# Value products of two context attentions, issued for two units at a time

## The chip, the cores and the metric

The kernel runs on one core of one Trainium2 chip. The metric is the device time of the whole program in microseconds (us), the median of several runs. The change touches two of the program's eight stages.

## The reference, cut to what matters

Eight layers act in turn on `x` of 4 batches x 512 tokens x 128 features. The first attention of layer 1 and the one of layer 3 look from these tokens at a context of 77 tokens, with 16 heads of 8 features:

```python
def _L1_xattn_ref(q, kv, mem, w_q, w_kv, w_concat):
    ...
    attn_score = jnp.einsum('bhid,bjd->bhij', qh, k) / np.sqrt(D_HEAD)
    attn_prob = jax.nn.softmax(attn_score, axis=-1)
    out = jnp.einsum('bhij,bjd->bhid', attn_prob, v)
    out = out.transpose(0, 2, 1, 3).reshape(B, L, D)
    return out @ w_concat
...
x = x + jnp.tanh(g_xattn[1]) * _L1_xattn_ref(_layernorm(x, axis=-1), ctx_1024, ctx_1024, ...)
...
x = x + jnp.tanh(g_xattn[3]) * _L3_xattn_ref(_layernorm(x, axis=-1), ctx_1024, ctx_1024, mask_Bx1xSxS2_bk1, ...)
```

In layer 1 keys and values are the same for all heads. Layer 3 has its own keys and values for each head, biases, and a mask that is added to the scores.

## The kernel before, in words

One function, `context_attention`, writes both stages; tile names begin with `l1x` or `l3x`. Its main part works in units. A unit is 128 tokens of one batch for a group of 4 heads (`R = 4`). Four units (`NT`) are all tokens of a batch for one group, and with 4 batches x 4 groups a stage has 64 units. Eight units (`U`) are a turn of the loop. The first and the last turn are written out with constant waits; the six between them are a loop on each engine, in which a wait compares a semaphore with a register (the helper `hold`, line 56).

For each unit, by line of the profile:

- TensorE, L984, `scores`: one product of 128 x 128 weights (`q_place`) with 308 columns (4 heads x 77 keys), into PSUM bank `u % 4`. An fp32 product of this kind is recorded as two MATMUL instructions, here called its two passes.
- VectorE, L1071 and L1080, `row_max` and `shift`: the maximum of each row is taken and subtracted. With the mask, `add_mask` (L1063) comes first.
- ScalarE, L1032, `exponentials`: the exponential, into `probs`.
- TensorE, L992, `turn_probs`: four transposes, one a head, of 128 columns each, into PSUM bank `4 + u % 2`.
- ScalarE, L1038, `copy_probs`: the turned probabilities (77 x 512) go to one of two places of `probsT`.
- TensorE, L1003, `sums`: the value products. Each of the 4 heads has a weight tile of 77 x 32 (`v_place`: the 8 value columns, and ones, whose product is the sum by which the result is divided later). The heads lie side by side in the array's columns (`tile_position=(0, r * 32)`), so the four run at the same time. In two passes each they are 8 LDWEIGHTS and 8 MATMULs a unit, of 128 columns, written to 128 columns of bank `6 + j`.
- Once in four units the bank is copied to `outT` (L943), by VectorE in l1x and by ScalarE in l3x, and GpSimd fills `q_place` (L964) and `v_place` (L966) anew.

The order on TensorE is written by hand in `body` (L1010 to L1018): the transposes of unit u, the scores of unit u + 4, the value products of unit u - 1. ScalarE takes the exponential of u + 1, then the copy of u. VectorE works 3 units ahead (2 for the maximum and the shift of l3x). No DMA is issued here.

Of the kernel before, what the change touches and what calls it, by code (L numbers as in the profile page):

```python
# [19 lines left out]
P = 128  # L20
B = 4
SEQ = 512
NT = SEQ // P
CTX = 77
# [800 lines left out]
def context_attention(k, name, wq, wk, wv, wo, gate, shared_values, q_bias=None, k_bias=None, v_bias=None, o_bias=None,  # L825
# [17 lines left out]
    with ExitStack() as ctx:  # L843
        def sb(n, shape, dt=F32):
            return k.sb(f"{name}_{n}", shape, dt, ctx)
# [1 line left out]
        qT, kT, keys = sb("qT", [P, B * SEQ]), sb("kT", [P, B, CTX]), sb("keys", [P, B, H, CTX])  # L847
        values = sb("values", [CTX, N, R, D])
        q_place, v_place = sb("q_place", [P, GT, SEQ]), sb("v_place", [CTX, GT, R, 32])
        shifted, probs, probsT = sb("shifted", [P, 4, R, CTX]), sb("probs", [P, PLACES, R, CTX]), sb("probsT", [CTX, 2, R * P])  # L850
        neg_max, outT = sb("neg_max", [P, 4, R]), sb("outT", [P, N, SEQ])
        masked = sb("masked", [P, B * NT, CTX]) if mask is not None else None
        heads_out, heads_outT = k.XN, XNT
# [84 lines left out]
                step(turn + 1, u - U)  # L938

        def copy_out(eng, copy, turn, j):  # L940
            hold(eng, summed, U + turn * U + (j + 1) * NT)
            out = outT[:, bass.ds(turn * GT + j, 1), :].rearrange("p o n -> p (o n)")
            copy(out, O(j)).then_inc(out_copied, 1)  # L943

# [8 lines left out]
        with nc.Block(no_gpsimd_drain=True) as block:  # L953
            @block.gpsimd
            def _(pool):


                pool.sem_inc(scored, U)
                pool.sem_inc(summed, U)
                with pool.Fori(0, TURNS) as turn:  # L960
                    for j in range(GT):

                        hold(pool, scored, turn * U + (j + 1) * NT)
                        nc.gpsimd.tensor_copy(q_place[:, j, :], qT[:, bass.ds(turn * GT // G * SEQ, SEQ)]).then_inc(placed, 1)  # L964
                        hold(pool, summed, turn * U + (j + 1) * NT)
                        nc.gpsimd.tensor_copy(v_place[:, j, :, 0:D],  # L966
                                              values[:, bass.ds(turn * GT + j, 1)].rearrange("s o r d -> s (o r) d")).then_inc(placed, 1)

            @block.tensor
            def _(pe):  # L970

                pe.sem_inc(shift_ready, 4)
                pe.sem_inc(copied, 2)
                pe.sem_inc(out_copied, GT)

                def scores(turn, u):
                    j, i = u // NT, u % NT
                    if i == 0:

                        hold(pe, placed, (turn * GT + j) * 2 + 1)  # L980

                    hold(pe, shift_ready, turn * U + u + 1)
                    mine = keys[:].rearrange("p b h s -> p (b h s)")[:, bass.ds((turn * GT + j) * (R * CTX), R * CTX)]
                    nc.tensor.matmul(ps[:, u % 4, 0:R * CTX], q_place[:, j, i * P:(i + 1) * P],  # L984
                                     mine, start=True, stop=True).then_inc(scored, 1)

                def turn_probs(turn, u):
                    hold(pe, expd, 4 + turn * U + u + 1)

                    hold(pe, copied, turn * U + u + 1)  # L990
                    for r in range(R):
                        ins = nc.tensor.transpose(PT(u)[:, r * P:(r + 1) * P], probs[:, u % PLACES, r, :], k.ident[:])  # L992
                    ins.then_inc(turned, 1)

                def sums(turn, u):
                    j, i = u // NT, u % NT
                    hold(pe, copied, 2 + turn * U + u + 1)
                    if i == 0:

                        hold(pe, placed, (turn * GT + j) * 2 + 2)  # L1000
                        hold(pe, out_copied, turn * GT + j + 1)
                    for r in range(R):
                        ins = nc.tensor.matmul(O(j)[r * 32:(r + 1) * 32, i * P:(i + 1) * P], v_place[:, j, r, :],  # L1003
                                               probsT[:, u % 2, r * P:(r + 1) * P], start=True, stop=True, tile_position=(0, r * 32))
                    ins.then_inc(summed, 1)

                for u in range(AHEAD):
                    scores(0, u)

                def body(turn, first, last):  # L1010
                    for u in range(U):
                        turn_probs(turn, u)
                        ahead(scores, turn, u + AHEAD, last)
                        if u >= 1:
                            sums(turn, u - 1)
                        elif not first:
                            sums(turn - 1, U - 1)
                    if last:  # L1018
                        sums(turn, U - 1)

                turns(pe, body)

            @block.scalar
            def _(act):

                act.sem_inc(turned, PLACES)

                def exponentials(turn, u):
                    hold(act, shift_ready, 4 + turn * U + u + 1)

                    hold(act, turned, turn * U + u + 1)
                    nc.scalar.activation(probs[:, u % PLACES], shifted[:, u % 4], ACT.Exp).then_inc(expd, 1)  # L1032

                def copy_probs(turn, u):
                    hold(act, turned, PLACES + turn * U + u + 1)

                    hold(act, summed, U - 2 + turn * U + u + 1)
                    nc.scalar.copy(probsT[:, u % 2, :], PT(u)).then_inc(copied, 1)  # L1038

                exponentials(0, 0)  # L1040

                def body(turn, first, last):
                    for u in range(U):
                        ahead(exponentials, turn, u + 1, last)
                        copy_probs(turn, u)
                        if mask is not None:
                            copies_out(act, nc.scalar.copy, turn, u, first, last)

                turns(act, body)

            @block.vector
            def _(dve):

                dve.sem_inc(expd, 4)

                def add_mask(turn, u):
                    n = turn * U + u
                    hold(dve, scored, U + n + 1)

                    hold(dve, expd, n + 1)  # L1060

                    tile = masked[:].rearrange("p (b i) s -> p b i s", b=B)[:, bass.ds(turn * GT // G, 1), u % NT, :]
                    nc.vector.tensor_tensor(shifted[:, u % 4], S(u), tile.broadcast_to([P, R, CTX]), ALU.add).then_inc(mask_added, 1)  # L1063

                def row_max(turn, u):
                    n = turn * U + u
                    if mask is None:
                        hold(dve, scored, U + n + 1)
                    else:
                        hold(dve, mask_added, n + 1)  # L1070
                    nc.vector.tensor_reduce(neg_max[:, u % 4], S(u) if mask is None else shifted[:, u % 4], AX.X, ALU.max,  # L1071
                                            negate=True).then_inc(maxed, 1)

                def shift(turn, u):
                    n = turn * U + u
                    hold(dve, maxed, n + 1)

                    hold(dve, expd, n + 1)
                    mine, m = shifted[:, u % 4], neg_max[:, u % 4]
                    nc.vector.tensor_tensor(mine, S(u) if mask is None else mine, m.unsqueeze(2).broadcast_to([P, R, CTX]),  # L1080
                                            ALU.add).then_inc(shift_ready, 1)


                def body(turn, first, last):
                    for u in range(U):
                        if mask is None:
                            ahead(row_max, turn, u + 3, last)
                            ahead(shift, turn, u + 3, last)
                            copies_out(dve, nc.vector.tensor_copy, turn, u, first, last)
                        else:  # L1090
                            ahead(row_max, turn, u + 2, last)
                            ahead(add_mask, turn, u + 3, last)
                            ahead(shift, turn, u + 2, last)

                if mask is None:
                    for u in range(3):
                        row_max(0, u)
                        shift(0, u)
                else:
                    add_mask(0, 0)  # L1100
                    for u in range(2):
                        row_max(0, u)
                        add_mask(0, u + 1)
                        shift(0, u)
                turns(dve, body)
# [1583 lines left out]
```

## Time and profile before

| | |
|---|---|
| median of 3 runs | 2083.19 us (2082.04 to 2083.95) |
| the profiled execution | 2076.07 us |
| its span, first to last instruction | 2074.2 us |
| TensorE MATMULs, busy | 1798.6 us (87%), 13820 instructions |
| weight loads | 1321.4 us (64%) |
| VectorE / ScalarE / GpSimd busy | 1283.9 (62%) / 1041.9 (50%) / 690.5 us (33%) |
| mean granted clock of TensorE | 0.930 of full speed |
| value products (L1003) of l1x | from 280.4 to 370.3 us of the span |
| value products (L1003) of l3x | from 1547.6 to 1637.5 us of the span |

The two stages' main parts are thus about 97 us each of 2074. The busy share of TensorE counts a MATMUL from its start to its modelled end, and MATMULs overlap; what one costs is better read as the distance from its start to the start of what follows it. The two decimals of a time line are 0.01 us.

### The profile page before, as it was taken

Reading aid. Unit: us, or ns where it says so; the run is one execution under the profiler, and the core shown is the slowest. Engines: PE = TensorE matmul, PEld = TensorE weight load, DVE = VectorE, ACT = ScalarE, POOL = GpSimd, SP = SyncE. Lnnn points to the kernel's source line nnn. Section 1 sums busy time; section 2 is a strip of 40 time slices with the busy share of each in tenths; the row PEclk is TensorE's granted clock in tenths of the full one; section 3 lists DMA queues with packets and bytes.
Section 4 is the critical chain, followed back from the end, with each engine's and each line's share of the span. In section 5 each row is a group of like instructions: output and inputs, shape, how many; then the busy total and the mean of one; then the engine's idle time right before and its main releaser. Section 6 shows DMA issues by size and latency. Waiting matters only on the chain. (4 is left out here: it accounts for less than half of the span.)

```text
span 2074.2 us, 45383 instructions
## 1 busy us (share of the span) xinstructions
PE 1798.6 (87%) x13820; PEld 1321.4 (64%) x13820; DVE 1283.9 (62%) x2907; ACT 1041.9 (50%) x2161; POOL 690.5 (33%) x648
## 2 busy tenths in 40 slices
PE   5679899788999997998999999899769879999654
PEld 3557655688888884886787588588645533333554
DVE  5633467528898876664665666566478767775432
ACT  4133346236666656554654655555327426666222
POOL 2000011027777753452352254235111031110065
PEclk9879989889999998999999999999879969999767
DMA  2300000000000000000000000000030000000022
GB/s 74 137 1 0 0 1 0 1 1 1 1 1 1 1 1 1 2 1 3 2 1 2 2 2 1 2 2 1 1 111 1 1 1 1 1 1 1 1 60 60
DMA packets 18809, 25.10 MB, mean 12 GB/s; under 512 B 2043, under 2 KB 15807, under 8 KB 17855
## 3 DMA queue, kind: packets, MB, share of 16 engines
q1 hardware_dynamic: 17599, 20.66, 2.9%
q0 software_dynamic: 1024, 2.10, 0.4%
q8 instruction: 100, 1.64, 0.3%
q14 instruction: 86, 0.70, 0.1%
HBM read 17.64 MB, written 5.11 MB: 11 GB/s over the span
## 5 line engine op out<-in xcount | busy, mean ns | idle before, releaser
L1961 DVE TENSOR_REDUCE l2x_neg_max<-ps 128x1 f32<-128x589 f32 x256 | 195.7, 766 | 169.2 <-PE ps L1771 166.7
L1350 POOL TENSOR_TENSOR l1f_sums<-l1f_sim 128x2048 f32<-128x2048 f32 x64 | 238.3, 3735 | 104.7 <-DVE l1f_chosen L1499 88.9
L1383 PE MATMUL ps<-l1f_diagonal,l1f_chosen 128*128 128x128 f32 x2048 | 239.5, 277 | 24.6 <-DVE l1f_chosen L1499 15.3
L1383 PEld LDWEIGHTS ps<-l1f_diagonal,l1f_chosen 128*128 128x128 f32 x2048 | 234.5, 193 | 35.5 <-DVE l1f_chosen L1499 18.1
L1799 PE MATMUL ps<-ident,product_keys 128*128 128x128 f32 (+1 forms) x1280 | 200.6, 280 | 6.0 <-DVE l2x_probsT L1967 3.6
L1911 ACT COPY l2x_probsT<-ps 128x256 f32<-128x256 f32 x256 | 95.7, 374 | 217.4 <-PE ps L1799 216.3
L1903 ACT ACTIVATE product_keys<-ps,l2x_neg_max 128x589 f32<-128x589 f32 x256 | 194.4, 759 | 7.4 <-DVE l2x_neg_max L1961 4.1
L1696 POOL TENSOR_TENSOR l2x_q_low<-early_experts,l2x_q_high 64x512 fp32r<-64x512 f32 x128 | 162.6, 1270 | 91.9 <-ACT l2x_q_high L1877 66.7
L2525 DVE TENSOR_REDUCE l3f_neg_max<-ps 128x2 f32<-128x1024 f32 x128 | 153.8, 1223 | 62.6 <-PE ps L2410 59.1
L1499 DVE SCALAR_TENSOR_TENSOR l1f_chosen<-l1f_sums,l1f_top,ps 128x1024 f32<-128x1024 f32 x128 | 157.5, 1272 | 33.5 <-ACT ps L1447 32.7
L1816 PE MATMUL ps<-l2x_probsT,product_keys 128*64 128x128 f32 (+1 forms) x2560 | 168.2, 277 | 6.3 <-ACT l2x_probsT L1911 3.4
L1447 ACT ACTIVATE ps<-l1f_sums,l1f_neg_max 128x1024 f32<-128x1024 f32 x128 | 141.6, 1117 | 48.0 <-DVE l1f_chosen L1499 47.4
L1799 PEld LDWEIGHTS ps<-ident,product_keys 128*128 128x128 f32 (+1 forms) x1280 | 136.1, 144 | 37.5 <-issue 27.2
L2434 PE MATMUL ps<-l3f_q_place,l3f_k_place 32*128 32x512 f32 x512 | 147.1, 640 | 12.6 <-DVE l3f_neg_max L2525 12.5
L1816 PEld LDWEIGHTS ps<-l2x_probsT,product_keys 128*64 128x64 f32 (+1 forms) x2560 | 138.4, 137 | 28.5 <-issue 28.5
L2410 PE MATMUL ps<-l3f_k_place,l3f_q_place 32*128 32x512 f32 x512 | 150.6, 675 | 2.3 <-DVE l3f_neg_max L2525 1.4
L1967 DVE COPY l2x_probsT<-ps 128x384 f32<-128x384 f32 x256 | 139.9, 548 | 8.7 <-PE ps L1799 8.7
L1771 PE MATMUL ps<-l2x_k_stack,l2x_q_high 128*128 (+2 forms) x512 | 135.4, 345 | 6.3 <-ACT product_keys L1903 6.3
L1771 PE MATMUL ps<-l2x_k_stack,l2x_q_low 128*128 (+2 forms) x512 | 130.1, 335 | 0.0
L2434 PEld LDWEIGHTS ps<-l3f_q_place,l3f_k_place 32*128 32x128 f32 x512 | 52.2, 186 | 94.2 <-DVE l3f_neg_max L2525 49.6
L1713 POOL COPY product_keys<-l2x_inverse 128x512 f32<-128x512 f32 x32 | 19.6, 612 | 272.3 <-DVE l2x_inverse L1972 272.3
L1771 PEld LDWEIGHTS ps<-l2x_k_stack,l2x_q_high 128*128 128x128 f32 x512 | 77.2, 190 | 26.0 <-issue 25.8
(435 smaller groups left out, 3428.3 us busy)
## 6 DMA issues: line engine op xcount, KB each, us to landing
early_experts<-in_l0f_w SPq DMA_DIRECT2D x2, 1024.0 KB
early_experts<-in_l3f_w SPq DMA_DIRECT2D x1, 2048.0 KB, 7.6
product_keys<-in_l3f_w SPq DMA_DIRECT2D x1, 2048.0 KB, 12.7
sorted_rows<-zeros SPq DMA_DIRECT2D x1, 1472.0 KB, 16.6
l3m_rows<-sorted_rows SPq DMA_DIRECT2D x4, 320.0 KB, 4.3
product_keys<-in_l1f_wq SPq DMA_DIRECT2D x1, 1024.0 KB, 7.6
product_keys<-in_l1f_wqT SPq DMA_DIRECT2D x1, 1024.0 KB, 9.1
sorted_y<-l3m_y SPq DMA_DIRECT2D x2, 512.0 KB, 3.2
```

What stands on the lines that cost most here:

```text
L1350: nc.gpsimd.tensor_tensor(sums[:, n % SUM_SLOTS].rearrange("p h (i j) -> p h i j", i=K), sim[:, t % 2, h:h + 2, :].unsqueeze(3).broadcast_ ...
L1383: ins = nc.tensor.matmul(TURNED[:, c * P:(c + 1) * P], chosen[:, n % CHOSEN_SLOTS, h % 2, c * P:(c + 1) * P], diagonal[:, t % 2, h, :], st ...
L1499: nc.vector.scalar_tensor_tensor(out=chosen[:, q % CHOSEN_SLOTS, h % 2, :], in0=sums[:, q % SUM_SLOTS, h % 2, :], scalar=top[:, t % 2, h, ...
L1696: nc.gpsimd.tensor_tensor(q_low[c:y, hp % 2, j, :], qT[a:z, hp, :], q_high[a:z, hp % 2, j, :].bitcast(F32), ALU.subtract).then_inc(q_place ...
L1771: ins = nc.tensor.matmul(S(u, keys), q[:, pair, j, i * P:(i + 1) * P], k_stack[:, (turn * 2 + pair) * 2 + j, keys], start=(part == 0), sto ...
L1799: ins = nc.tensor.transpose(ps[0:rows, piece_bank(part, u), at:at + P], probs[:, u % 2, c * P:c * P + rows], k.ident[:])
L1816: ins = nc.tensor.matmul(ps[j * D:(j + 1) * D, 6, i * P:(i + 1) * P], v_place[0:n, pair, c, j * D:(j + 1) * D], probsT[0:n, duo % 2, j, c, ...
L1903: nc.scalar.activation(probs[:, u % 2, :], S(u), ACT.Exp, bias=neg_max[:, u % 2:u % 2 + 1], accum_out=total[:, pair, i, j:j + 1]).then_inc ...
L1961: nc.vector.tensor_reduce(neg_max[:, u % 2:u % 2 + 1], S(u), AX.X, ALU.max, negate=True).then_inc(maxed, 1)
L2410: nc.tensor.matmul(ps[:, S_BANK[r], :], q_place[rows_of(r), n % SLOTS, i * P:(i + 1) * P], k_place[rows_of(r), n % SLOTS, :], start=True, ...
L2434: nc.tensor.matmul(ps[:, bank, :], k_place[rows_of(r), n % SLOTS, c * P:(c + 1) * P], q_place[rows_of(r), n % SLOTS, :], start=True, stop= ...
L2525: nc.vector.tensor_reduce(out, ps[:, 2 * half:2 * half + 2, :], AX.X, ALU.max, negate=True).then_inc(*maxed.up())
```

## The change

The value products are issued once for two neighbouring units, with 256 columns a head where there were two sets with 128.

```diff
-        shifted, probs, probsT = sb("shifted", [P, 4, R, CTX]), sb("probs", [P, PLACES, R, CTX]), sb("probsT", [CTX, 2, R * P])
+        shifted, probs, probsT = sb("shifted", [P, 4, R, CTX]), sb("probs", [P, PLACES, R, CTX]), sb("probsT", [CTX, 2, R, 2, P])
...
-                def sums(turn, u):
-                    j, i = u // NT, u % NT
-                    hold(pe, copied, 2 + turn * U + u + 1)
+                def sums(turn, duo):
+                    j, i = duo // (NT // 2), duo % (NT // 2)
+                    hold(pe, copied, 2 + turn * U + 2 * duo + 2)
...
-                        ins = nc.tensor.matmul(O(j)[r * 32:(r + 1) * 32, i * P:(i + 1) * P], v_place[:, j, r, :],
-                                               probsT[:, u % 2, r * P:(r + 1) * P], start=True, stop=True, tile_position=(0, r * 32))
+                        ins = nc.tensor.matmul(O(j)[r * 32:(r + 1) * 32, i * 2 * P:(i + 1) * 2 * P], v_place[:, j, r, :],
+                                               probsT[:, duo % 2, r].rearrange("s j n -> s (j n)"), start=True, stop=True,
+                                               tile_position=(0, r * 32))
...
                         turn_probs(turn, u)
                         ahead(scores, turn, u + AHEAD, last)
-                        if u >= 1:
-                            sums(turn, u - 1)
-                        elif not first:
-                            sums(turn - 1, U - 1)
+                        if u >= 2 and u % 2 == 0:
+                            sums(turn, u // 2 - 1)
+                        elif u == 0 and not first:
+                            sums(turn - 1, U // 2 - 1)
...
-                    hold(act, summed, U - 2 + turn * U + u + 1)
-                    nc.scalar.copy(probsT[:, u % 2, :], PT(u)).then_inc(copied, 1)
+                    hold(act, summed, U // 2 - 1 + turn * (U // 2) + u // 2)
+                    nc.scalar.copy(probsT[:, u // 2 % 2, :, u % 2, :], PT(u).rearrange("s (r n) -> s r n", r=R)).then_inc(copied, 1)
```

`probsT` holds four units where it held two: two pairs, and within a pair the columns of one head lie next to each other. A copy therefore writes four runs of 128 elements with gaps, where it wrote 512 in a row. All waits on `summed` count pairs now; the bank copies (L943) and GpSimd's `v_place` wait for the same products as before.

TensorE in the loop of l1x, before: each unit's transposes (L992) and scores (L984) are followed by value products (L1003) of 128 columns.

```order
L1003 MATMUL ps<-l1x_probsT,l1x_v_place 32x128 x4
L56 REGISTER_ALU
L992 MATMUL ps<-ident,l1x_probs 77x128 x4
L984 MATMUL ps<-l1x_keys,l1x_q_place 128x308
L56 REGISTER_ALU
L1003 MATMUL ps<-l1x_probsT,l1x_v_place 32x128 x4
```

The same place in the changed kernel:

```order
L1003 MATMUL ps<-l1x_probsT,l1x_v_place 32x256 x4
L56 REGISTER_ALU x2
L992 MATMUL ps<-ident,l1x_probs 77x128 x4
L984 MATMUL ps<-l1x_keys,l1x_q_place 128x308
L56 REGISTER_ALU x2
L992 MATMUL ps<-ident,l1x_probs 77x128 x4
L984 MATMUL ps<-l1x_keys,l1x_q_place 128x308
L56 REGISTER_ALU
L56 ISA
L1003 MATMUL ps<-l1x_probsT,l1x_v_place 32x256 x4
```

One set of value products now stands between two pairs of transposes and scores; in every second unit the transposes follow the scores at once.

The end of l1x on TensorE, before, where no scores are left:

```order
L984 MATMUL ps<-l1x_keys,l1x_q_place 128x308
L1003 MATMUL ps<-l1x_probsT,l1x_v_place 32x128 x4
L992 MATMUL ps<-ident,l1x_probs 77x128 x4
L1003 MATMUL ps<-l1x_probsT,l1x_v_place 32x128 x4
L992 MATMUL ps<-ident,l1x_probs 77x128 x4
L1003 MATMUL ps<-l1x_probsT,l1x_v_place 32x128 x8
```

and in the changed kernel:

```order
L984 MATMUL ps<-l1x_keys,l1x_q_place 128x308
L992 MATMUL ps<-ident,l1x_probs 77x128 x4
L1003 MATMUL ps<-l1x_probsT,l1x_v_place 32x256 x4
L992 MATMUL ps<-ident,l1x_probs 77x128 x8
L1003 MATMUL ps<-l1x_probsT,l1x_v_place 32x256 x4
L992 MATMUL ps<-ident,l1x_probs 77x128 x4
L1003 MATMUL ps<-l1x_probsT,l1x_v_place 32x256 x4
```

Three of the 32 sets of 256 columns come after the last scores, and the very last one holds 256 columns where it held 128.

## Rows read from the trace of the kernel before

**Rows 1.** Windows: length, then busy of PE, PEld, DVE, ACT, POOL; granted clock, DMA
```profile
289.70:360.00 70.30, 70.30 (x672) 40.79 (x672) 52.05 (x109) 45.30 (x97) 9.59 (x24) 1.00 0.00 1
1557.00:1628.00 71.00, 71.00 (x677) 41.40 (x677) 62.90 (x147) 51.72 (x109) 9.60 (x24) 1.00 0.00 1
```
**Rows 2.** Timeline in l1x's loop: start, duration, engine, line, operation, [idle before]
```profile
318.60 0.42 PE L1003 MATMUL ps<-l1x_probsT,l1x_v_place 77*32 77x128 f32 x8
...
318.96 0.66 PE L992 MATMUL ps<-ident,l1x_probs 128*77 128x128 f32 x4
...
319.46 0.68 PE L984 MATMUL ps<-l1x_keys,l1x_q_place 128*128 x2
319.83 0.58 ACT L1038 COPY l1x_probsT<-ps 77x512 f32<-77x512 f32 x1 [0.53 <-PE ps L992]
...
320.07 0.43 PE L1003 MATMUL ps<-l1x_probsT,l1x_v_place 77*32 77x128 f32 x8
...
321.54 0.42 PE L1003 MATMUL ps<-l1x_probsT,l1x_v_place 77*32 77x128 f32 x8
```
**Rows 3.** Timeline at l1x's start, where scores and transposes follow each other directly
```profile
278.84 0.68 PE L984 MATMUL ps<-l1x_keys,l1x_q_place 128*128 128x308 f32 x2
279.37 0.60 PE L992 MATMUL ps<-ident,l1x_probs 128*77 128x128 f32 x4
279.80 0.68 PE L984 MATMUL ps<-l1x_keys,l1x_q_place 128*128 128x308 f32 x2
```
**Rows 4.** Timeline of TensorE in the last stage: value products of 512 columns
```profile
1732.73 1.06 PE L2457 MATMUL ps<-XNT,l3f_v_place 128*32 128x512 f32 x8
1733.61 1.90 PE L2457 MATMUL ps<-perceiver,l3f_v_place 128*32 128x512 f32 x16
1735.33 1.04 PE L2457 MATMUL ps<-l3f_late_probs,l3f_v_place 128*32 128x512 f32 x8
```
**Rows 5.** Timeline at the end of l1x, after the last scores
```profile
365.96 0.66 PE L992 MATMUL ps<-ident,l1x_probs 128*77 128x128 f32 x4
...
366.66 0.58 ACT L1038 COPY l1x_probsT<-ps 77x512 f32<-77x512 f32 x1 [0.53 <-PE ps L992]
...
367.14 0.46 ACT L1032 ACTIVATE l1x_probs<-l1x_shifted 128x308 f32<-128x308 f32 x1
...
368.09 0.46 ACT L1032 ACTIVATE l1x_probs<-l1x_shifted 128x308 f32<-128x308 f32 x1
...
368.80 0.66 PE L992 MATMUL ps<-ident,l1x_probs 128*77 128x128 f32 x4
...
369.50 0.58 ACT L1038 COPY l1x_probsT<-ps 77x512 f32<-77x512 f32 x1 [0.37 <-PE ps L992]
...
370.14 0.42 PE L1003 MATMUL ps<-l1x_probsT,l1x_v_place 77*32 77x128 f32 x8 [0.32 <-ACT l1x_probsT L1038]
370.63 0.69 DVE L943 COPY l1x_outT<-ps 128x512 f32<-128x512 f32 x1 [2.89 <-PE ps L1003]
```
**Rows 6.** Timeline of VectorE at l3x's start, back to back
```profile
1546.27 0.47 DVE L1063 TENSOR_TENSOR l3x_shifted<-ps,l3x_masked 128x308 f32<-128x308 f32 x1
...
1547.42 0.47 DVE L1063 TENSOR_TENSOR l3x_shifted<-ps,l3x_masked 128x308 f32<-128x308 f32 x1
```
**Rows 7.** Timeline in l3x's loop: VectorE beside a GpSimd copy
```profile
1587.77 0.48 DVE L1063 TENSOR_TENSOR l3x_shifted<-ps,l3x_masked 128x308 f32<-128x308 f32 x1 [0.39 <-PE ps L984]
...
1588.13 0.61 POOL L964 COPY l3x_q_place<-l3x_qT 128x512 f32 x1
...
1588.16 0.91 DVE L1080 TENSOR_TENSOR l3x_shifted<-l3x_shifted,l3x_neg_max 128x308 f32<-128x308 f32 x1
...
1589.38 0.46 DVE L1063 TENSOR_TENSOR l3x_shifted<-ps,l3x_masked 128x308 f32<-128x308 f32 x1
```
**Rows 8.** Groups of ScalarE by line and shape: xcount | busy us, mean ns | idle before
```profile
L1886 ACT CAST l2x_k_stack<-ps 64x308 fp32r<-64x308 f32 x16 | 6.6, 412 | 0.1
L463 ACT COPY l0x_ckT<-ps 128x308 f32<-128x308 f32 x1 | 0.4, 416 | 0.8 <-PE ps L446 0.8
```

More of the change, by code:

```diff
@@ L940, in copy_out @@
         def copy_out(eng, copy, turn, j):
-            hold(eng, summed, U + turn * U + (j + 1) * NT)
+            hold(eng, summed, U // 2 + turn * (U // 2) + (j + 1) * (NT // 2))
             out = outT[:, bass.ds(turn * GT + j, 1), :].rearrange("p o n -> p (o n)")
@@ L958, in _ @@
                 pool.sem_inc(scored, U)
-                pool.sem_inc(summed, U)
+                pool.sem_inc(summed, U // 2)
                 with pool.Fori(0, TURNS) as turn:
@@ L964, in _ @@
                         nc.gpsimd.tensor_copy(q_place[:, j, :], qT[:, bass.ds(turn * GT // G * SEQ, SEQ)]).then_inc(placed, 1)
-                        hold(pool, summed, turn * U + (j + 1) * NT)
+                        hold(pool, summed, turn * (U // 2) + (j + 1) * (NT // 2))
                         nc.gpsimd.tensor_copy(v_place[:, j, :, 0:D],
@@ L1013, in body @@
                         ahead(scores, turn, u + AHEAD, last)
-                        if u >= 1:
-                            sums(turn, u - 1)
-                        elif not first:
-                            sums(turn - 1, U - 1)
+                        if u >= 2 and u % 2 == 0:
+                            sums(turn, u // 2 - 1)
+                        elif u == 0 and not first:
+                            sums(turn - 1, U // 2 - 1)
                     if last:
-                        sums(turn, U - 1)
+                        sums(turn, U // 2 - 1)
                 turns(pe, body)
```

## The prediction, made before the changed kernel was run

> **What bounds the kernel now.** Only the two context attentions change, so I read their stretches. The first view is busy time in windows. In both loops TensorE has an instruction running the whole time (70.30 of 70.30 us in l1x, 71.00 of 71.00 in l3x), at a granted clock of 1.00, the 2.4 GHz level, while ScalarE has 45.30 and 51.72 and VectorE 52.05 and 62.90 us [rows 1]. So TensorE's order sets the time, and VectorE of l3x is the next.
>
> Busy time does not tell what a step costs, since MATMULs overlap; distances between starts in the timeline do. In the loop [rows 2]: value products at 318.60, transposes at 318.96, scores at 319.46, value products at 320.07 and again at 321.54. A unit is 1.47 us: 0.36 for the products, 0.50 for the transposes, 0.61 for the scores. At the start of l1x the order that the change makes for every second unit already stands once [rows 3]: scores at 278.84, transposes at 279.37, scores at 279.80. Here scores take 0.53 and transposes 0.43, together 0.96 us. So putting one set of value products into the stream costs 1.47 - 0.96 = **0.51 us**, of which its own slot is 0.36; the other 0.15 are lost on either side: 0.08 between the scores and the products, 0.07 in the transposes behind.
>
> What do 256 columns cost? The last stage has the same kind of product, four heads side by side, with 512 columns [rows 4]: the row of x16 (four passes of four heads) starts at 1733.61 and the next at 1735.33, 0.43 us a pass, or 0.107 us for 128 columns. Two passes of 128 are 0.215 of the slot of 0.36, so some 0.145 of it do not depend on the columns. With 256 columns both passes together grow by 0.215 us.
>
> **The change part by part.** *In the steady stream*, one set for a pair costs 0.51 + 0.215 = 0.725 us where two cost 1.02: 0.295 us less a pair, and a unit takes 1.32 us on average instead of 1.47. Up to the transposes of unit 60, the last to be preceded by scores, there are 59 sets before and 29 now: 59 x 0.51 = 30.1 against 29 x 0.725 = 21.0, that is **-9.1 us** a stage.
>
> *The end* gets longer. After the last scores ScalarE sets the pace. From the transposes of unit 60 at 365.96 to the last bank copy at 370.63 it is 4.67 us [rows 5]. Now, with 0 at those transposes: the copy follows at 0.70 (365.96 to 366.66), the next exponential 0.48 behind (366.66 to 367.14). The transposes of 61 wait for the set of the pair (58, 59) and start at 0.59 + 0.57 = 1.16, with the slot 0.36 + 0.215 = 0.57; copy of 61 at 1.86, exponential of 63 at 2.34, transposes of 63 0.71 later (368.09 to 368.80) at 3.05; copy at 3.75, last products 0.64 behind (369.50 to 370.14) at 4.39, bank copy after 0.49 + 0.215 at 5.10. That is **+0.43 us** a stage.
>
> *The start of l3x*: its first transposes wait for exponentials that VectorE delivers 1.15 us apart (1546.27 to 1547.42, [rows 6]), not for TensorE, so one direct unit costs 1.15 instead of 0.96: **+0.2 us**, once.
>
> *The copy with gaps* (77 x 512 as four runs of 128): the trace has no such copy of this size. The nearest is L1886, which puts 308 elements into l2x's key stack as four runs of 77 with gaps, in 412 ns, while L463 copies 308 in one run in 416 ns [rows 8]. I take zero. A bound from above is double the 0.58 us, if gaps cost what nothing here shows; that end is a rival below.
>
> *The wait of a pair for its second copy* is the place where cover shrinks. In the loop the transposes start at 318.96, their copy runs from 319.83 to 320.41, and their products start at 321.54 [rows 2]: a reserve of 1.13 us. Now the products of the second unit come after one unit in between, not after another set too: 0.50 + 0.53 + 0.43 + 0.61 = 2.07 us behind its transposes instead of 2.58. The reserve falls to 0.62 us. In the loops some of it goes to waits taken one by one against registers (order rows above). I take zero. Behind this wait the next transposes are queued, and behind them everything. From below the cost is zero, since the copy can't be needed later than now; above it would be 0.1 us a pair for each 0.1 us by which the copy and those waits exceed 2.07.
>
> *Moved, at no cost:* waits of ScalarE on `summed` ask for a pair two pairs back, issued before the transposes that the copy needs anyway; with 1.32 us a unit ScalarE, which takes 0.95 between exponentials (367.14 to 368.09, [rows 5]), has 0.37 left. The bank copies and GpSimd's `v_place` wait for the last set of a group, which keeps its place in the order. GpSimd's queue holds nothing else. Weight loads of the products are halved; they lie beside MATMULs and are in the slot already.
>
> **The sum**, against the profiled execution's span: 2074.2 - 2 x (9.1 - 0.43) + 0.2 = 2057.1 us, **17.1 us** less. What lies around the span (2076.07 for the execution) and the 7.1 us to the median stay: 2083.19 - 17.1 = **2066.1 us**.
>
> **A rule of the skill against these rows.** The row shows time in proportion to the columns: 0.43 us a pass of 512, 0.107 for 128 [rows 4]. The Trainium skill, page TensorE: Matmul & The Clock Gate, section Back-to-back issue gap, gives 81 ns a matmul at 128 columns and 131 ns at 512 in a stream with weight loads, 1.6 times for four times the columns. By that an estimate for 256 columns is 1.2 passes of 128, and a pair would gain about 0.47 us instead of 0.295.
>
> **The rivals.** *A. VectorE or the chain behind it holds l3x back, or the direct order costs more in a loop* (22%). In l3x VectorE does three operations a unit: back to back 1.15 us [rows 6]; once in four units GpSimd's copy of `q_place` at 1588.13 meets one, which takes 0.91 us, and the unit is 1.61 (1587.77 to 1589.38, [rows 7]). Four units are 3 x 1.15 + 1.61 = 5.06 of 5.28 us that TensorE will take. That is 4% of room; its busy time over the 48.3 units of the window is 1.30 a unit [rows 1], 2%. If the alternation of 0.96 and 1.68 us between scores spoils it, l3x keeps half its gain (2070.5) or none (2074.8). The other way into this band: rows 3 are from the turn with constant waits. If in the loops transposes behind scores lose the 0.15 us a unit after all, a pair gains 0.145 us: 2 x (29 x 0.145 - 0.43) = 7.5 us, 2075.6. Against it: the waits before the transposes are then long satisfied. For the band: 2070 to 2076.
>
> *B. The copy with gaps makes ScalarE the bound* (4%): the case of slower. If it took 1.16 us, ScalarE would need 0.95 + 0.58 = 1.53 a unit, over TensorE's old 1.47, and 120 units would take 0.06 more each: 2083.19 + 7 = 2090. It decides from a copy of 0.58 + (1.47 - 0.95) = 1.10 us on; below 0.95 us nothing is lost. Rows 8 speak against it.
>
> *C. The columns cost less than they do in rows 4* (4%): a pass of 256 like one of 128 would give a pair at 0.51, 2 x (30 x 0.51 - 0.2) = 30 us less, 2053. By the ratio of the Trainium skill's page TensorE: Matmul & The Clock Gate, section Back-to-back issue gap, an estimate is 2056.
>
> *D. Nothing measurable comes of it* (5%): the pair's products wait for the second copy by 0.27 us (17.1 us over 64 pairs); 2083. For it: only 0.62 us of reserve. Against it: copies of l1x and l3x all take 0.58.
>
> **The numbers.** The forecast has 65%, with its own range 2063 to 2069 (0.03 us a pair either way is 2 us; repeated runs spread by 2). The range of 8 in 10 takes in most of A: **2062.5 to 2075**. About 0.2%, 4.2 us, is what a measurement can tell from no change. Faster by more than that (under 2079.0): the forecast, A and C, 0.91. Within: D, 0.05. Slower: B, 0.04.
>
> **What would show it.** In the loops: 256 MATMULs of L1003 a stage, a distance of 2.64 us between sets, 0.57 from a set to the transposes, 0.53 and 0.43 in the unit without products. TensorE without idle time. The copy at 0.58 us. l3x as long as l1x to 0.5 us from first to last product (each 89.9 before, from 280.4 to 370.3 and 1547.6 to 1637.5; about 80 after). A wait of the weight loads of L1003 on ScalarE's copy, or a distance over 2.7 us in l3x alone, would prove it wrong.

## The result, and the profile after

The changed kernel takes 2067.96 us, the median of 5 runs (2064.88 to 2068.64), against 2082.04 us of the kernel before (5 runs, 2075.72 to 2083.95): a ratio of 0.9939, with a 95% interval of 0.9918 to 0.996, so 8 to 17 us less. The same two kernels in a later comparison gave 2066.84 against 2079.5 us, 0.994 (0.9924 to 0.9956). Forecast were 2066.1 us and a gain of 17.1; measured were gains of 14.1 and 12.7.

**Windows** in the loops of l1x and l3x, as in [rows 1] (length, busy of PE, PEld, DVE, ACT and POOL, granted clock, DMA), of after:

```profile
289.70:354.00 64.30, 64.30 (x492) 39.43 (x490) 51.31 (x111) 46.23 (x99) 9.61 (x24) 1.00 0.00 1
1549.00:1614.00 65.00, 65.00 (x491) 39.37 (x489) 58.64 (x147) 52.91 (x111) 11.40 (x24) 1.00 0.00 0
```

TensorE is still without a gap, at the same granted clock. It also still sets the pace, but ScalarE has gone from 64% to 72% of the window in l1x (46.23 of 64.30) and from 73% to 81% in l3x (52.91 of 65.00): the same work in less time. VectorE is busier than ScalarE in both, 80% in l1x (51.31 of 64.30) and 90% in l3x (58.64 of 65.00), so by busy shares alone it would be the one to suspect in l3x.

**Timeline** of TensorE in l1x's loop, which answers to [rows 2] (start, duration, engine, line, operation):

```profile
319.31 0.64 PE L1003 MATMUL ps<-l1x_probsT,l1x_v_place 77*32 77x256 f32 x8
319.88 0.66 PE L992 MATMUL ps<-ident,l1x_probs 128*77 128x128 f32 x4
320.38 0.68 PE L984 MATMUL ps<-l1x_keys,l1x_q_place 128*128 x2
320.90 0.60 PE L992 MATMUL ps<-ident,l1x_probs 128*77 128x128 f32 x4
321.34 0.69 PE L984 MATMUL ps<-l1x_keys,l1x_q_place 128*128 x2
321.95 0.64 PE L1003 MATMUL ps<-l1x_probsT,l1x_v_place 77*32 77x256 f32 x8
```

From start to start: products 0.57, transposes 0.50, scores 0.52, transposes 0.44, scores 0.61. A pair takes 2.64 us, where two units took 2.94.

**One line's instructions**, after: first the value products (durations in ns as least, median and greatest, then first and last start), then what ended TensorE's idle time before them (us, times).

```profile
L1003 PE MATMUL ps<-l1x_probsT,l1x_v_place x256: 379/392/404, 285.0 to 365.1; 77*32 77x256 f32 x128
...
its engine sat idle before it (us, times) until:
...
ACT l1x_probsT L1039: 1.9, 3
ACT l3x_probsT L1039: 1.9, 3
```

There are 256 MATMULs a stage, in l3x too. The three waits on the copy are two sets, both after the last scores: weight loads and MATMULs are counted apart, and the last set, at 364.83, waits with both. In the loop no set waits for its copy. The next view is ScalarE's copy, which now writes with gaps:

```profile
L1039 ACT COPY l1x_probsT<-ps x64: 568/581/582, 282.5 to 364.2; 77x512 f32<-77x512 f32 x64
```

The contiguous one took 582 ns. These gaps cost nothing.

**The end of l1x**, timeline of after, answering to [rows 5]:

```profile
360.50 0.60 PE L992 MATMUL ps<-ident,l1x_probs 128*77 128x128 f32 x4
...
364.20 0.58 ACT L1039 COPY l1x_probsT<-ps 77x512 f32<-77x512 f32 x1 [0.49 <-PE ps L992]
...
364.83 0.64 PE L1003 MATMUL ps<-l1x_probsT,l1x_v_place 77*32 77x256 f32 x8 [0.67 <-ACT l1x_probsT L1039]
365.54 0.69 DVE L943 COPY l1x_outT<-ps 128x512 f32<-128x512 f32 x1 [3.11 <-PE ps L1003]
```

From the transposes of unit 60 (360.50) to the last bank copy (365.54) it is 5.04 us, where 5.10 were worked out and 4.67 were before.

**Where the time went.** I take three lengths out of the traces: for each attention the time from its first scores to its last bank copy, with the distances of its sets of value products up to the last scores (28 in a stage with pairs), and what is left of the span for the rest of the program.

| kernel | span | l1x | sets apart in l1x | l3x | sets apart in l3x | rest |
|---|---|---|---|---|---|---|
| before | 2074.2 | 96.78 | 1.47 | 96.96 | 1.47 | 1880.5 |
| before_again | 2079.6 | 96.77 | 1.47 | 97.11 | 1.47 | 1885.7 |
| after | 2066.0 | 88.06 | 2.64 x28 | 90.11 | 2.64 x17, 2.69 to 2.75 x11 | 1887.8 |
| after_again | 2065.2 | 88.06 | 2.64 x28 | 89.49 | 2.64 x17, 2.69 to 2.89 x11 | 1887.7 |

l1x is 8.72 us shorter, in each pair of profiles. l3x is 6.85 shorter in the first pair and 7.62 in the second; some of its sets come late. The rest, whose code is the same, is 7.3 us longer in the first pair and 2.0 in the second. That is why the span went down by only 8.2 us from before to after: the profiled execution of before was a quick one (2076.07 us where the median is 2082 to 2083). So spans of single executions can't be compared here to a few us; the stages' own lengths can.

All 11 late sets of each profile stand in the six turns that are a loop. The distances in the first and the last turn, which are written out with constant waits, are those of l1x, though ScalarE makes its bank copies there too.

**The late sets of l3x**, timeline of after in its loop:

```profile
1576.20 0.64 PE L1003 MATMUL ps<-l3x_probsT,l3x_v_place 77*32 77x256 f32 x8
...
1576.44 0.58 ACT L943 COPY l3x_outT<-ps 128x512 f32 x1
...
1576.92 0.47 ACT L1033 ACTIVATE l3x_probs<-l3x_shifted 128x308 f32<-128x308 f32 x1
...
1577.27 0.69 PE L984 MATMUL ps<-l3x_keys,l3x_q_place 128*128 x2
...
1577.60 0.55 PEld L992 LDWEIGHTS ps<-ident,l3x_probs 128*77 128x77 f32 x4
1577.79 0.60 PE L992 MATMUL ps<-ident,l3x_probs 128*77 128x128 f32 x4
...
1578.18 0.30 PEld L984 LDWEIGHTS ps<-l3x_keys,l3x_q_place 128*128 128x128 f32 x2
...
1578.23 0.74 PE L984 MATMUL ps<-l3x_keys,l3x_q_place 128*128 x2
...
1578.90 0.64 PE L1003 MATMUL ps<-l3x_probsT,l3x_v_place 77*32 77x256 f32 x8
```

The sets are 2.70 us apart (1576.20 to 1578.90). In l3x ScalarE also copies the finished bank of sums out. That copy (1576.44) stands ahead of an exponential, which starts 0.48 behind it and ends at 1577.39. The transposes that need it start on time (0.52 behind the scores), but their first weights were loaded only shortly before, the weights of the next scores come at 1578.18, and those scores take 0.74 instead of 0.68 us. That the bank copy is the cause is so far only read from the order; `banks_moved` below tries it.

### The profile page after: what moved, and what is told of

Its sections match the earlier page's. It is cut to its first block and busy times, and to the rows that moved or that the text cites. A ratio compares the mean times of both kernels' runs of the same rounds, so it can differ in the third digit from the quotient of the medians.

```text
span 2066.0 us, 44373 instructions
## 1 busy us (share of the span) xinstructions
PE 1791.0 (87%) x13308; PEld 1324.3 (64%) x13308; DVE 1277.8 (62%) x2907; ACT 1042.3 (50%) x2161; POOL 692.7 (34%) x648
## 3 DMA queue, kind: packets, MB, share of 16 engines
HBM read 17.64 MB, written 5.11 MB: 11 GB/s over the span
## 6 DMA issues: line engine op xcount, KB each, us to landing
product_keys<-in_l3f_w SPq DMA_DIRECT2D x1, 2048.0 KB, 12.6
```

## The experiments

**Both kernels once more**, as the measure of what an execution can differ by.

> The kernel before, unchanged, as a control. Theory 1 (the difference of the two profiled executions outside l1x and l3x, +7.4 us, is spread between executions of the same code): the starts of the stages move against the first profile of before by as much again, some us in l0x, l1f or l2x, while the sets of value products in l1x and l3x stand 1.47 us apart as before and take 89.7 us from the first to the last. Theory 2 (the change itself slows the other stages, by its code or its tiles' places): the stages stand within 0.5 us of the first profile of before. Ratio 1.000 either way.

> The changed kernel, unchanged, with more rounds. If the gain is that of the two stages (8.7 + 6.9 = 15.6 us of 2082), the ratio is 0.9925, give or take 0.001. If the other stages are slowed by the change (+7.4 us), it is 0.996. In the trace the sets of l1x stand 2.64 us apart again; those of l3x alternate between 2.64, 2.69 and 2.75.

Measured: before_again 2077.88 us against 2079.5, ratio 1.0 (0.9989 to 1.0011); after_again 0.994 (0.9924 to 0.9956). The stages' lengths are in the table above. In before_again the rest of the program took 5.2 us more than in before, with the same code: the first theory, spread between executions, explains most of the 7.3 us. For after_again neither value was met: 0.994 lies between the 0.9925 of the stages' gain, which its interval just includes, and the 0.996 of stages slowed by the change, which it excludes. Some 2 to 4 us of loss elsewhere stay possible. The start of l3x differs between executions whatever the kernel. Windows that begin at its first scores, of before:

```profile
1541.49:1545.49 4.00, 3.88 (x9) 2.44 (x10) 2.49 (x6) 0.46 (x1) 0.80 (x3) 0.64 0.00 0
```

and of after:

```profile
1536.06:1540.06 4.00, 4.00 (x8) 2.65 (x9) 2.50 (x6) 0.46 (x1) 0.80 (x3) 0.50 0.00 0
```

The granted clock was 0.64 of full speed on average in before and 0.50, the 1.2 GHz level, in after, and 3.87 against 4.27 us passed from the first scores to the first transposes. The kernel before has both: 3.87 in its one profile and 4.26 in before_again. So this is no effect of the change, and the like-for-like gain in l3x is that of the second pair, 7.6 us.

**One stage alone.** In each of these, one attention is computed by the old function and the other by the changed one:

```diff
-    context_attention(k, "l1x", ...)
+    context_attention_pairs(k, "l1x", ...)
```

> Pairs in l1x alone, l3x as before. The two gains add: l1x is 8.7 us shorter, from its first scores to the first transposes behind it, l3x stays with 1.47 us a unit; 2074, ratio 0.996. If the gain of one stage were given back in the next, l1f would start as late as before.

> Pairs in l3x alone, l1x as before. l3x is 6.9 to 8.5 us shorter: 6.9 if its late sets (0.9 us in all) and its slow start come again, 8.0 if the slow start (some 0.5 us at half the clock in the first two transposes) was that execution's own; 2075, ratio 0.9965. The sets in the loop stand 2.69 and 2.75 us apart in every second place again, if that is of the order of the work and not of the execution.

Measured: l1x_only 2072.7 us, ratio 0.9967 (0.995 to 0.9983); l3x_only 2072.15 us, ratio 0.9963 (0.9945 to 0.998). Each stage brings its own gain: in l1x_only l1x takes 88.06 us as in after, in l3x_only l3x takes 89.35, with 17 sets 2.64 apart and 11 at 2.69 to 2.79. The product of the two ratios is 0.9930, and after's 0.9939 and 0.994 lie near it. The late sets of l3x have nothing to do with l1x.

**Is it the wider product, or the rarer turn to value products?** In `two_sets` the order of units is that of the change, but the pair's products are issued as two sets of 128 columns behind each other:

```diff
-                    for r in range(R):
-                        ins = nc.tensor.matmul(O(j)[..., i * 2 * P:(i + 1) * 2 * P], ..., probsT[:, duo % 2, r]...)
+                    for h in range(2):
+                        for r in range(R):
+                            at = (i * 2 + h) * P
+                            ins = nc.tensor.matmul(O(j)[..., at:at + P], ..., probsT[:, duo % 2, r, h], ...)
```

> Pairs in the order of the change, but as two sets of 128 columns a head, one right behind the other. If the cost of a set lies in going over to the four side by side and back (between scores and products, and in the transposes behind), the set of a pair takes 0.145 + 4 x 0.107 = 0.57 to 0.60 us to the transposes, the sets stand 2.64 to 2.67 us apart, and the time is that of the change (0.993 to 0.994). If each set of 128 carries its 0.145 us by itself, whatever stands ahead of it, the slot is 0.72, the distance 2.79, and the gain is half: 0.9965.

Measured: 2063.65 us, ratio 0.9927 (0.9908 to 0.9946). Timeline of TensorE in its l1x loop:

```profile
318.68 0.64 PE L1005 MATMUL ps<-l1x_probsT,l1x_v_place 77*32 77x128 f32 x16
319.25 0.66 PE L992 MATMUL ps<-ident,l1x_probs 128*77 128x128 f32 x4
...
321.32 0.65 PE L1005 MATMUL ps<-l1x_probsT,l1x_v_place 77*32 77x128 f32 x16
```

Sixteen MATMULs of 128 columns hold the same slot of 0.57 us as eight of 256, and the sets of a pair are 2.64 to 2.65 apart. So the number of products and loads costs at most 0.01 us a pair at this size. The gain is wholly that of going over to the side-by-side products and back once a pair instead of once a unit; the 256 columns of the title are not needed for it. The Trainium skill, page TensorEngine Tiling (Array Packing), section Key Properties, says that a change of tiling mode drains the engine; the run agrees in direction. It does not separate such a drain from the wait that stands ahead of each set, which `two_sets` also takes once a pair.

**Is the reserve of the second copy real?** `early_set` puts each pair's products behind the scores that follow its own second transposes, so that a set asks for a copy just begun:

```diff
-                        if u >= 2 and u % 2 == 0:
-                            sums(turn, u // 2 - 1)
-                        elif u == 0 and not first:
-                            sums(turn - 1, U // 2 - 1)
-                    if last:
-                        sums(turn, U // 2 - 1)
+                        if u % 2 == 1:
+                            sums(turn, u // 2)
```

> Pairs, but each set right after the scores that follow the transposes of its second unit, one unit earlier. The copy of the second unit ends 1.45 us behind its transposes; with a release and the waits the products can start 1.65 us behind them, where the order would have them at 1.04. The sets then stand 0.50 + 0.53 + 1.65 + 0.57 = 3.25 us apart and the time is 2066 + 62 x 0.61 = 2104, slower than before. If TensorE's queue hid the copy, the distance would stay 2.64.

Measured: 2113.48 us in a single execution, 35 us over the kernel before in the same comparison (2078.62). Timeline of its l1x loop:

```profile
317.74 0.60 PE L992 MATMUL ps<-ident,l1x_probs 128*77 128x128 f32 x4
...
318.49 0.58 ACT L1035 COPY l1x_probsT<-ps 77x512 f32<-77x512 f32 x1
...
319.21 0.64 PE L1003 MATMUL ps<-l1x_probsT,l1x_v_place 77*32 77x256 f32 x8 [0.35 <-ACT l1x_probsT L1035]
```

The idle time before L1003 that its copy ended, from the view of one line (us, times; weight loads and MATMULs are counted apart):

```profile
ACT l3x_probsT L1035: 28.5, 37
ACT l1x_probsT L1035: 20.8, 35
```

From transposes to products 1.47 us pass, 0.72 of them from the copy's start to the products. The MATMULs alone stood still for the copy before 56 of the 64 sets, 36.0 us in all. The sets are mostly 2.86 us apart where the waits are constants; in the loop of l1x every second distance is 3.06 and the others 3.46 to 3.74, in that of l3x most are 3.46 to 3.48. On average it is 3.19 and 3.39, and the stages take 106.4 and 114.3 us. Expected were 3.25 us in both and 2104: the direction and the cause hold, the size in l3x was missed, and no run shows why l3x lost more. The change with its set one unit later waits for no copy in the loop. So the place of the set, not only its size, decides the sign of this edit.

**What makes the sets of l3x late?** `banks_moved` makes ScalarE's copies of finished banks one unit later. The exponential behind such a copy then belongs to transposes that come after a set of value products, and no longer to those of a direct unit, which follow scores at once:

```diff
-                            copies_out(act, nc.scalar.copy, turn, u, first, last)
+                            if u == 3 and not first:
+                                copy_out(act, nc.scalar.copy, turn - 1, 1)
+                            elif u == U - 1:
+                                copy_out(act, nc.scalar.copy, turn, 0)
+                                if last:
+                                    copy_out(act, nc.scalar.copy, turn, 1)
```

> The change, with ScalarE's two bank copies of a turn of l3x behind the copies of units 3 and 7 instead of 2 and 6. If the late sets of l3x (2.69 and 2.74 us in every second place) come from the bank copy, 0.48 us, that stands ahead of the exponential of unit 4 or 0, whose transposes and scores TensorE issues through waits against registers, all sets stand 2.64 us apart and the first and last set 79.8 us, like those of l1x, instead of 80.7. If VectorE is behind it, the distances stay. The time changes by 0.9 us, less than can be measured.

> The change with the bank copies of l3x moved, timed. In the look its l3x took 88.57 us from the first scores to the last bank copy, against 89.35 to 90.11 of the change and 96.96 before; with l1x at 88.06 against 96.78 the two stages are 8.7 + 8.4 = 17.1 us shorter: ratio 0.992, give or take 0.001, 0.0004 below the change, which the timing can't tell.

Measured: 2066.49 us in a single execution; banks_timed, the same kernel in six, 2062.19 us (2058.67 to 2066.24), ratio 0.9908 (0.9887 to 0.9929). Timeline of banks_moved in the place that was late:

```profile
1576.75 0.64 PE L1003 MATMUL ps<-l3x_probsT,l3x_v_place 77*32 77x256 f32 x8
...
1577.22 0.46 ACT L1033 ACTIVATE l3x_probs<-l3x_shifted 128x308 f32<-128x308 f32 x1
...
1578.61 0.58 ACT L943 COPY l3x_outT<-ps 128x512 f32 x1
...
1578.78 0.68 PE L984 MATMUL ps<-l3x_keys,l3x_q_place 128*128 x2
...
1579.39 0.64 PE L1003 MATMUL ps<-l3x_probsT,l3x_v_place 77*32 77x256 f32 x8
```

The exponential starts 0.47 us behind the set instead of 0.72, the scores take 0.68 again, and all 28 distances up to the last scores are 2.64 (one at the end grows from 1.90 to 2.05). l3x takes 88.57 us in both profiles, 0.9 less than in after_again. This is shown: the bank copy ahead of the exponential of a direct unit makes the late sets, and VectorE's third operation, which is unchanged in this kernel, is not enough to make them. It has the lowest ratio of the kernels run. Of its lower ratio 0.9 us, or 0.0004, are explained; its interval overlaps with that of the change, and I claim no more.

**Can more be had: four units a set?** `quad` issues the products once for four units, with 512 columns (the waits are changed to match, which is left out here):

```diff
-shifted, probs, probsT = ..., sb("probsT", [CTX, 2, R, 2, P])
+shifted, probs, probsT = ..., sb("probsT", [CTX, 2, R, NT, P])
...
-                        if u >= 2 and u % 2 == 0:
-                            sums(turn, u // 2 - 1)
+                        if u == NT:
+                            sums(turn, 0)
                         elif u == 0 and not first:
-                            sums(turn - 1, U // 2 - 1)
+                            sums(turn - 1, 1)
```

> Value products once for four units, 512 columns a head. If a set costs 0.295 us plus 0.215 us for each 128 columns, it costs 1.155 us, the sets stand 4 x 0.96 + 1.155 = 5.00 us apart (5.28 for two pairs), up to the last scores a stage is 59 x 0.51 - 14 x 1.155 = 13.9 us shorter than before, and the end, by the chain of ScalarE, 1.3 us longer: 12.6 us a stage against 8.7 with pairs; about 2057, ratio 0.989. If the longer sets leave ScalarE and VectorE too little evenness in l3x, l3x gains nothing over pairs: 2061.

Measured: 2076.9 us, ratio 0.9984 (0.997 to 0.9999), where 0.989 was expected: a miss. Sets should have been 5.00 us apart; they are mostly 5.22 to 5.34 in the loop of l1x and 5.70 to 5.74 in that of l3x. Timeline of quad in l1x's loop:

```profile
316.81 0.60 PE L992 MATMUL ps<-ident,l1x_probs 128*77 128x128 f32 x4
...
317.63 0.58 ACT L1036 COPY l1x_probsT<-ps 77x512 f32<-77x512 f32 x1
...
318.12 0.46 ACT L1030 ACTIVATE l1x_probs<-l1x_shifted 128x308 f32<-128x308 f32 x1
...
318.26 0.68 PE L984 MATMUL ps<-l1x_keys,l1x_q_place 128*128 x2
...
318.92 0.63 PE L992 MATMUL ps<-ident,l1x_probs 128*77 128x128 f32 x4
...
320.08 1.06 PE L1000 MATMUL ps<-l1x_probsT,l1x_v_place 77*32 77x512 f32 x8
...
321.08 0.66 PE L992 MATMUL ps<-ident,l1x_probs 128*77 128x128 f32 x4
```

The set itself holds 1.00 us (320.08 to 321.08), as the columns say. What fails are the three units in direct order between two sets, at 0.96 us each for TensorE: the transposes at 318.92 come 0.66 behind the scores at 318.26, where 0.53 is usual. They need an exponential (318.12) that stands in ScalarE's queue behind a copy (317.63), which needs the transposes of two units before (316.81). This chain took 0.82 + 0.49 + 0.80 = 2.11 us for two units, where TensorE would take 1.92. In the first turn, with its constant waits, it is shorter:

```profile
279.23 0.60 PE L992 MATMUL ps<-ident,l1x_probs 128*77 128x128 f32 x4
...
279.87 0.58 ACT L1036 COPY l1x_probsT<-ps 77x512 f32<-77x512 f32 x1
...
280.35 0.46 ACT L1030 ACTIVATE l1x_probs<-l1x_shifted 128x308 f32<-128x308 f32 x1
...
281.14 0.60 PE L992 MATMUL ps<-ident,l1x_probs 128*77 128x128 f32 x4
```

Here the copy starts 0.64 us behind the transposes and the whole is 1.91 us: TensorE keeps its 0.96 a unit, and from the transposes at 282.10 to those four units later, at 287.09, it is 4.99 us, where 5.00 were forecast. In the loop it is mostly 5.22 to 5.34. So ScalarE has the time for direct units; what is too long in the loop is the chain through both engines. That the waits against registers lengthen it is read from this comparison, and no run isolates it. In l3x, the window of quad:

```profile
1549.00:1614.00 65.00, 61.64 (x364) 34.81 (x363) 55.15 (x139) 49.42 (x104) 8.81 (x22) 1.00 0.00 0
```

and its timeline:

```profile
1572.00 0.58 ACT L943 COPY l3x_outT<-ps 128x512 f32 x1
...
1572.48 0.47 ACT L1030 ACTIVATE l3x_probs<-l3x_shifted 128x308 f32<-128x308 f32 x1
...
1573.29 0.63 PE L992 MATMUL ps<-ident,l3x_probs 128*77 128x128 f32 x4 [0.39 <-ACT l3x_probs L1030]
```

TensorE is now idle for 3.4 of 65.0 us, mostly waiting for exponentials. Two more kernels divide this. `quad_banks` is quad with the bank copies placed as in banks_moved; `quad_no_mask` is quad without the mask being added in l3x, which is VectorE's third operation there:

```diff
-                      ..., mask=w["l3x_mask"][:])
+                      ..., mask=None)
```

> Sets for four units, with ScalarE's bank copies of l3x behind the copies of units 3 and 7. If the bank copy ahead of the exponential of the unit that follows is what holds l3x back with four units (5.70 us between sets, against 5.25 in l1x), the sets of l3x come down to 5.25 to 5.40 us, first to last set to 77 to 79 us, and the time to about 2066. If VectorE with its three operations a unit is the cause, they stay at 5.7.

> Sets for four units; l3x without its mask, so the mask is not added to the scores (that part of the computation is left out) and l3x runs like l1x: two operations a unit on VectorE, which also makes the bank copies. If VectorE's third operation is the cause, the sets of l3x stand 5.25 us apart here and 5.7 with the bank copies moved; if ScalarE's bank copy is, 5.25 in both.

Measured: quad_banks 2072.09 us, ratio 0.9951 (0.9931 to 0.9972); quad_no_mask 2071.62 in a single execution. The stages:

| kernel | l1x | l3x | sets apart in l3x | rest of the span |
|---|---|---|---|---|
| quad | 87.18 | 94.08 | 5.70 to 5.79 | 1888.7 |
| quad_banks | 87.35 | 91.56 | 5.51 to 5.61 | 1891.3 |
| quad_no_mask | 87.33 | 87.12 | 5.11 to 5.31 | 1895.4 |

The bank copies are 0.15 to 0.2 us of each distance, and 2.5 of the 6.9 us that l3x has over l1x in quad; without the mask l3x is like l1x. The two kernels differ in two things, though: without a mask the bank copies also go to VectorE, as in l1x, while in quad_banks they stay on ScalarE in another place. So the step from 5.51 to 5.61 down to 5.11 to 5.31 is not the third operation's alone. The trace of quad_banks names VectorE as well: in l3x 20 exponentials wait for its shift, 5.0 us in all, as this one does:

```profile
1575.92 0.46 ACT L1030 ACTIVATE l3x_probs<-l3x_shifted 128x308 f32<-128x308 f32 x1 [0.25 <-DVE l3x_shifted L1083]
```

Here the rival with VectorE has its case: three operations take 1.15 us [rows 6]; at 1.32 us a unit on average they had room, in runs of 0.96 they have none. Neither of the two expected outcomes came pure; both causes have a share.

One thing stays open. quad's two stages together take 181.3 us, 12.6 less than those of before_again (193.9), yet its median is only 1.7 us below the kernel before. About 5 us of this are the profiled execution, which took 2071.79 us where the median of quad is 2076.9. The rest of the program is also longer, 1888.7 to 1895.4 us in these three kernels, against 1885.7 in before_again. Part of that stands in l2x, in products whose code is the same. Groups of after, by line (busy, mean ns | idle before):

```profile
L1750 PE MATMUL ps<-l2x_inT,perceiver 128*128 128x512 f32 x128 | 59.4, 619 | 8.4 <-issue 8.4
```

and of quad:

```profile
L1747 PE MATMUL ps<-l2x_inT,perceiver 128*128 128x512 f32 x128 | 60.1, 621 | 14.2 <-issue 14.2
```

TensorE stands still before them for 14.2, 13.1 and 12.6 us in quad, quad_banks and quad_no_mask, and for 8.4 to 9.6 us in the ten other profiles, with nothing that the profile shows to wait for. So this goes with the kernels that have sets of four. No run isolates why.

## Why the prediction was right or wrong, step by step

- **The set of a pair at 0.725 us, a pair 0.295 cheaper.** Right. 2.64 us were forecast and 2.64 is measured, 28 times in l1x; the slot is 0.57 as worked out. The column term from the last stage's rows holds over three sizes: slots of 0.36, 0.57 and 1.00 us for 128, 256 and 512 columns are 0.21 for each 128 more (0.64 over 3). The order without a set (0.96 us) keeps its price in the loop for one direct unit at a time, so the half of rival A that doubted it is out for pairs. With three direct units in a row (quad) it is 1.0 to 1.1 us.
- **The end, +0.43.** 5.10 us forecast, 5.04 measured, from 4.67: +0.37. l1x as a whole: -8.67 forecast, -8.72 measured.
- **The rule weighed.** The slots rise by the same 0.21 us from 128 to 256 columns and by twice that to 512; a pair is 2.64 apart, not the 2.47 or so that 0.47 us of gain would make it. The Trainium skill, page TensorE: Matmul & The Clock Gate, section Back-to-back issue gap, has 512 columns at 1.6 times the price of 128; for these products, four side by side in f32, the trace does not agree. Rival C is out.
- **The copy with gaps, zero.** Right: 581 ns for 582. Rival B is out.
- **The wait for the second copy, zero.** Right in the loop: TensorE waits for that copy with two sets a stage, both after the last scores. `early_set` shows that the term was worth its paragraph: one unit of distance is between a gain of 13 and a loss of 35 us.
- **Moved things, zero. This step failed in l3x.** The prediction said of ScalarE that it had 0.37 us left a unit, and of the bank copies that they wait for the last set of a group, "which keeps its place in the order". It counted their order, not their 0.48 us. In a unit with a bank copy the 0.37 is overdrawn. It also took the mean of 1.32 us a unit, where the spare time is uneven: the transposes of a direct unit come 1.02 us behind the ones before, the others 1.62. 11 of 28 sets come 0.05 to 0.25 us late, 0.8 to 1.1 us in all, and `banks_moved` gives them back. All late sets stand in the loop; in the turns with constant waits the same bank copies delay none. By the prediction's own sign, a distance over 2.7 us in l3x alone, this step was wrong. Its remark that l3x would match l1x to 0.5 us from first to last product missed too (80.66 and 79.84).
- **Rival A** had the right effect in l3x and the wrong engine. It put the danger on VectorE beside GpSimd's copy; in the pair order moving ScalarE's bank copy alone removed the late sets. Only at four units a set do both show.
- **The start of l3x, +0.2.** With the late sets gone l3x takes 88.57 and l1x 88.06 us: 0.51 apart, where they were 0.18 to 0.34 before. Some 0.2 to 0.3 more would fit, but 0.15 of it is the one longer distance at the end of `banks_moved`, and the start varies with the granted clock by 0.4 us and more, so this is not resolved.
- **The sum.** Two stages: -17.1 forecast, -16.3 measured like for like; the difference is the bank copies' 0.9, less 0.1. The timed gains of 14.1 and 12.7 us are lower still, 3.0 and 4.4 us short of the forecast, and only 0.8 of that is explained. 16.3 us would be a ratio of 0.9922, within the first interval and just below the second. The rest of the program is 1884.4 to 1889.9 us in the profiles of after, after_again, l1x_only, two_sets, early_set, banks_moved and its timed twin, and 1880.5 to 1885.7 in those of before, before_again and l3x_only. Whether that is chance of the executions or something that l1x's earlier end does to later stages, so few profiles can't tell. The 2067.96 us lie 1.9 above the forecast and inside its own range; 1.15 of the missing gain doesn't show in that, by luck, since the kernel before took 2082.04 us in this comparison and not the 2083.19 from which the forecast was counted.

## What to carry to other kernels

Price an operation by how far starts move with it and without it, not by its own duration: here a set cost 0.51 us with 0.215 us of columns in it, and grouping the sets of two units saved the remainder, and splitting the group's columns again cost nothing. Grouping also makes the pace uneven: set the engines behind, and the chain that leads through them and back, against the fastest run of units between two sets, not against the mean, and count every extra instruction of a unit there. And the products that wait for ScalarE's copy wanted a whole unit of distance; one place earlier turned the gain into a loss of 35 us.

## What was not expected of the hardware

- Sixteen f32 MATMULs of 128 columns hold TensorE as long as eight of 256 (0.57 us), to 0.01 us: the loads and issues of twice the number are hidden.
- An exponential that came 0.25 us later (0.72 for 0.47 behind the set) delays the stream by only 0.06, and not at the transposes that need it but at the scores behind, whose second weights come late.
- The same order of work has a longer way through ScalarE in the loops: its copy starts 0.64 to 0.70 us behind the transposes in the turns with constant waits and mostly 0.75 to 0.87 in those that wait against registers. In the pairs of l1x this costs nothing, since sets are 2.64 us apart in both kinds of turn; in groups of four the direct units slow down in the loop.
- Executions of one kernel differ by 2 to 2.5 us in a stage with no difference in its code (before and before_again, from the first to the last instruction on the stage's own tiles: 87.9 and 90.4 us in l0x, 322.2 and 324.3 in l3f), and l3x starts at a mean granted clock of 0.64 in some and 0.50 in others.
- In the three kernels with sets of four, whose code differs in l1x and l3x alone, TensorE stood 12.6 to 14.2 us before l2x's products, where it is 8.4 to 9.6 in all others, with no cause found.
